# Key blocks of a small vision block: masked copies out of PSUM in place of DMA transfers, with scores and softmax one scan step earlier

**Profile.** How to read it: one execution, slowest core, us unless ns; L and a number is a source line. 1 busy time by engine, 2 the same in 40 slices (tenths; PEclk the granted TensorE clock), 3 DMA queues, 4 the chain that set the end, 5 groups by cost and what they waited for, 6 DMA issues and landing times.

```text
span 98.8 us, 2995 instructions
## 1 busy us (share of the span) xinstructions
PE 84.6 (86%) x1211; PEld 72.0 (73%) x1211; DVE 66.2 (67%) x176; ACT 47.9 (48%) x115; POOL 48.5 (49%) x69
## 2 busy tenths in 40 slices
PE   4977999887979977999999799999999999877500
PEld 2346899875868657879879589989999999845200
DVE  4847985768564645992637799599358698599520
ACT  0087750041355823899538366991737922333300
POOL 7702309702500599999960395978505336220310
PEclk9999999999999999999999999999999999999996
DMA  1999988999930362100000000000000000210011
GB/s 43 387 314 340 290 143 214 225 381 357 311 107 0 78 144 63 40 20 0 7 0 7 0 3 7 0 0 0 0 0 0 0 7 0 61 48 0 0 46 61
DMA packets 9581, 9.15 MB, mean 93 GB/s; under 512 B 3552, under 2 KB 8544, under 8 KB 9568
## 3 DMA queue, kind: packets, MB, share of 16 engines
q1 hardware_dynamic: 8032, 7.52, 27.0%
q10 hardware_dynamic: 1536, 1.44, 4.7%
HBM read 7.65 MB, written 0.52 MB: 83 GB/s over the span
## 4 chain that ended last, share of the span: by engine, by line
PE 37%; POOL 22%; DVE 16%; issue 9%; ACT 6%; DMA 5%; POOLq 1%; SPq 0%; DVEq 0%
PE bank L357 28%; PE bank L349 6%; POOL w_lo L1373 5%; DMA early<-in_x_dram 5%; POOL ternary_space L1405 5%; POOL hb_space L1460 3%; POOL w_lo L1412 3%; POOL rstd L1378 2%; DVE early L1180 2%; ACT early_r L800 2%; DVE early_r L992 1%; DVE stats L1034 1%; POOL fw_in L1452 1%; DVE h L1023 1%; ACT ff_space L294 1%
## 5 line engine op out<-in xcount | busy, mean ns | idle before, releaser
L357 PE MATMUL bank<-early_r 128*128 128x256 f32 x88 | 12.4, 289 | 1.0 <-DVE early_r L992 0.5
L357 PEld LDWEIGHTS bank<-early_r 128*128 128x128 f32 x88 | 11.0, 190 | 1.9 <-ACT early_r L948 1.2
L357 PE MATMUL bank<-late_r,w_hi 128*128 128x256 f32 x64 | 11.6, 285 | 0.0
L926 ACT ACTIVATE ff_space<-bank,b1c 128x256 f32<-128x256 f32 x16 | 8.0, 501 | 6.5 <-PE bank L357 6.5
L823 ACT ACTIVATE early<-turned_rows 128x64 f32<-128x64 f32 x16 | 4.1, 255 | 12.5 <-DVE turned_rows L1030 12.4
L357 PEld LDWEIGHTS bank<-late_r,w_hi 128*128 128x128 f32 x64 | 9.2, 188 | 0.4 <-issue 0.4
L1405 POOL TENSOR_SCALAR ternary_space<-fw_in,wsc 128x256 f32<-128x256 f32 x4 | 5.2, 1304 | 7.4 <-DVE wsc L1018 7.4
L1378 POOL TENSOR_TENSOR rstd<-var,neg_half 128x2 f32<-128x2 f32 (+1 forms) x5 | 3.9, 777 | 9.6 <-DVE var L1044 4.8
L357 PE MATMUL bank<-w_hi,early_r 128*128 128x256 f32 x40 | 8.3, 286 | 0.0
L349 PE MATMUL bank<-cst,early 128*128 128x128 f32 x44 | 7.3, 281 | 0.9 <-DVE early L1180 0.9
L349 PEld LDWEIGHTS bank<-cst,early 128*128 128x128 f32 x44 | 5.0, 142 | 3.5 <-issue 1.5
(11 more groups left out here) (159 smaller groups left out, 222.3 us busy)
## 6 DMA issues: line engine op xcount, KB each, us to landing
ff_space<-in_L_attn_W_dram SPq DMA_DIRECT2D x2, 1024.0 KB, 8.7
early<-in_x_dram SPq DMA_DIRECT2D x3, 512.0 KB, 7.3
early<-in_L_tok_W_dram ACTq DMA_DIRECT2D x3, 256.0 KB, 3.5
x<-in_L_tok_pos_emb_dram ACTq DMA_DIRECT2D x4, 128.0 KB, 8.8
blocks<-k_rows SPq DMA_DIRECT2D x4, 128.0 KB, 2.9
out_dram<-early SPq DMA_DIRECT2D x4, 128.0 KB
cst<-in_consts_dram SPq DMA_DIRECT2D x1, 456.0 KB, 4.4
a_in<-in_L_attn_A_dram SPq DMA_DIRECT2D x1, 256.0 KB, 10.0
```

Source lines behind the costliest of these rows:

```text
L357: ins = nc.tensor.matmul(dst, lhs[i][a], rhs[i][b], start=first and n == 0, stop=last and n == len(passes) - 1, skip_group_check=check)
L926: ins = nc.scalar.activation(dst, bank[j % 4][:, (j // 4) * D:(j // 4 + 1) * D], ACT.Gelu, bias=b1c[:, j:j + 1])
```

**Old kernel.**

- time, median of 3 runs: 101.12 us (101.07 to 101.36)
- profiled execution: its own time / its span: 100.61 us / 98.8 us
- PE busy: 84.6 us (86%)
- VectorE (DVE) busy: 66.2 us (67%)
- ScalarE (ACT) busy: 47.9 us (48%)
- GpSimd (POOL) busy: 48.5 us (49%)
- transfers `blocks<-k_rows`: 4, 128 KB, 2.9 us from issue to landing (median)

**Task.**

```python
q = (xn @ Wq).reshape(B, T, H, hd).transpose(0, 2, 1, 3)
kk = (xn @ Wk).reshape(B, T, 1, hd).transpose(0, 2, 1, 3)
vv = (xn @ Wv).reshape(B, T, 1, hd).transpose(0, 2, 1, 3)
att = jax.nn.softmax(q @ jnp.swapaxes(kk, -1, -2) / np.sqrt(hd), axis=-1)
attn_out = (att @ vv).transpose(0, 2, 1, 3).reshape(B, T, D) @ Wo
def step(h, xt):
    h = jnp.tanh(h @ A.T + xt @ Wb)
    y = h @ Wc + Dp * xt
    return (h, y)
_, ys = jax.lax.scan(step, h0, jnp.swapaxes(xn, 0, 1))
deep_out = attn_out + jnp.swapaxes(ys, 0, 1)
x2 = residual + deep_out * m + residual * skip_gate * (1.0 - m)
```

**Change tried.**

`k_rows` and its transfers go. ScalarE and VectorE each write two of the four row groups of `blocks` directly from PSUM bank 2, in two masked copies of 32 partitions by 512 columns for each group. In TensorE's program `scores`, `probs_to_keys` and `attend` move ahead by about one scan step; the matching parts of ScalarE's and VectorE's programs (maximum, shift, exponential, sums, ranking, copies) move with them. The numbers of all other operations stay.

```diff
-            sp.wait_ge(k_rows_ready, 2)
-            for g in range(HPC // 2):
-                place_keys(sp, g)
...
@@ scores @@
-                pe.wait_ge(k_placed, 16 * HPC // 2)
+                pe.wait_ge(keys_act, 4)
+                pe.wait_ge(keys_dve, 4)
...
@@ TensorE @@
+            scores(0)
             mix_states(0)
+            scan_step(6)
+            scores(1)
             mix_skip(0)
-            scan_step(6)
-            scores(0)
             scan_step(7)
-            scores(1)
+            mix_states(1)
             scan_step(8)
-            mix_states(1)
+            probs_to_keys(0)
+            mix_skip(1)
             scan_step(9)
-            mix_skip(1)
-            probs_to_keys(0)
+            probs_to_keys(1)
             scan_step(10)
-            probs_to_keys(1)
-            scan_step(11)
             mix_skip(2)
             mix_skip(3)
             attend(0)
-            scan_step(12)
+            scan_step(11)
             attend(1)
             heads_to_features(0)
+            scan_step(12)
             mix_states(2)
...
@@ ScalarE @@
-            act.wait_ge(k_done, 1)
-            act.wait_ge(mask_odd_ready, 1)
-            for odd in range(2):
-                nc.scalar.activation(k_rows[:, odd], bank[2][:, :], ACT.Copy,
-                                     scale=mask_odd[:, odd:odd + 1]).then_inc(k_rows_ready, 1)
+            def place_keys(g):
+                act.wait_ge(k_done, 1)
+                act.wait_ge(mask_odd_ready, 1)
+                act.wait_ge(zeros_dve, 1)
+                rows = slice(2 * g * HD, 2 * (g + 1) * HD)
+                for odd in range(2):
+                    nc.scalar.activation(blocks[rows, 2 * g + odd], bank[2][rows, :], ACT.Copy,
+                                         scale=mask_odd[rows, odd:odd + 1]).then_inc(keys_act, 1)
+
+            place_keys(0)
...
             tanh_step(4)
-            scores_by_batch()
+            place_keys(1)
             scaled_queries(1, 1)
             copy_after(vsd_done, 1, v_sd[:].rearrange("p n d -> p (n d)"), bank[3][:, :], vsd_ready)
             tanh_step(5)
+            scores_by_batch()
+            weights_hi(ld_w1, 32, [(w1_hi[:, 0], w1_in[:, 0])], w1_hi_ready)
+            exp_half(0)
             tanh_step(6)
-            weights_hi(ld_w1, 32, [(w1_hi[:, 0], w1_in[:, 0])], w1_hi_ready)
+            exp_half(1)
             tanh_step(7)
+            weights_hi(ld_w1, 32, [(w1_hi[:, 1], w1_in[:, 1])], w1_hi_ready)
+            tanh_step(8)
             mask_by_row()
-            exp_half(0)
-            tanh_step(8)
...
@@ VectorE @@
+            def place_keys(g):
+                dve.wait_ge(k_done, 1)
+                dve.wait_ge(zeros_pool, 1)
+                rows = slice(2 * g * HD, 2 * (g + 1) * HD)
+                for odd in range(2):
+                    nc.vector.tensor_scalar(blocks[rows, 2 * g + odd], bank[2][rows, :], mask_odd[rows, odd:odd + 1], None,
+                                            ALU.mult).then_inc(keys_dve, 1)
+
+            dve.wait_ge(mask_odd_ready, 1)
+            place_keys(2)
...
             turn(4)
+            place_keys(3)
             ternary_scales()
...
             step(nc.vector.tensor_tensor(gt[:], other, own, ALU.is_gt))
             n = step(nc.vector.tensor_tensor(eq[:], other, own, ALU.is_equal))
+            n_max0 = shift_max(0)
+            shift(0, n_max0)
             turn(6)
+            shift(1, shift_max(1))
+            turn(7)
+            n_sum0 = sums(0)
             after(n)
...
-            turn(7)
-            shift(0, shift_max(0))
             turn(8)
-            shift(1, shift_max(1))
+            n_sum1 = sums(1)
+            turn(9)
             dve.wait_ge(mask_rows_ready, 1)
...
-            turn(9)
-            n_sum0 = sums(0)
             turn(10)
-            n_sum1 = sums(1)
-
+            scale_heads(0, n_sum0)
             turn(11)
-            scale_heads(0, n_sum0)
+            scale_heads(1, n_sum1)
             turn(12)
-            scale_heads(1, n_sum1)
             heads(1)
```

More of the change, by code:

```diff
@@ L132, in vit_block @@
         repeat = sb("repeat", [P, NT, P])
-        k_rows = sb("k_rows", [P, 2, R])
-        warm = k_rows[:, 0]
+        warm = sb("warm", [P, R])[:, :]
         mask_odd = sb("mask_odd", [P, 2])
@@ L233, in vit_block @@
         repeat_ready = sem("repeat_ready")
-        k_done, k_rows_ready, k_placed = sem("k_done"), sem("k_rows_ready"), sem("k_placed")
+        k_done, keys_act, keys_dve = sem("k_done"), sem("keys_act"), sem("keys_dve")
         vsd_done, vsd_ready, v_placed = sem("vsd_done"), sem("vsd_ready"), sem("v_placed")
@@ L294, in group_patches @@
             return (engine.copy if engine is nc.scalar else engine.tensor_copy)(dst, src)
-        def place_keys(queue, g):
-            rows = slice(2 * g * HD, 2 * (g + 1) * HD)
-            queue.dma_start(blocks[rows, 2 * g:2 * g + 2], k_rows[rows]).then_inc(k_placed, 16)
         @block.sync
@@ L504, in spread_values @@
             def spread_values():
-                pe.wait_ge(k_rows_ready, 2)
                 pe.wait_ge(vm_ready, 1)
@@ L874, in _ @@
             tanh_step(5)
+            scores_by_batch()
+            weights_hi(ld_w1, 32, [(w1_hi[:, 0], w1_in[:, 0])], w1_hi_ready)
+            exp_half(0)
             tanh_step(6)
-            weights_hi(ld_w1, 32, [(w1_hi[:, 0], w1_in[:, 0])], w1_hi_ready)
+            exp_half(1)
             tanh_step(7)
+            weights_hi(ld_w1, 32, [(w1_hi[:, 1], w1_in[:, 1])], w1_hi_ready)
+            tanh_step(8)
             mask_by_row()
-            exp_half(0)
-            tanh_step(8)
-            weights_hi(ld_w1, 32, [(w1_hi[:, 1], w1_in[:, 1])], w1_hi_ready)
             def gated_rows(t):
@@ L884, in gated_rows @@
                 nc.scalar.activation(hc[:, t], h[:, t], ACT.Copy, scale=c_rows[:, t:t + 1]).then_inc(hc_ready, 1)
-            exp_half(1)
+            copy_after(pT_done, 1, pT[:, 0:512], bank[6][:, :], pT_ready)
             tanh_step(9)
+            copy_after(pT_done, 2, pT[:, 512:1024], bank[7][:, :], pT_ready)
             down_weights_hi(0)
-            copy_after(pT_done, 1, pT[:, 0:512], bank[6][:, :], pT_ready)
             tanh_step(10)
-            copy_after(pT_done, 2, pT[:, 512:1024], bank[7][:, :], pT_ready)
             gated_rows(0)
@@ L894, in _ @@
             tanh_step(11)
+            down_weights_hi(2)
             gated_rows(2)
-            gated_rows(3)
-            tanh_step(12)
-            down_weights_hi(2)
             def heads(n):
@@ L904, in _ @@
             heads(0)
+            tanh_step(12)
+            gated_rows(3)
             tanh_step(13)
```

**Predicted.** The prediction took TensorE to set the pace with its work unchanged: waits added of 0.5 + 0.6 + 0.9 + 1.0 = 3.0 us, less 1.2 us removed, made it 1.8 us slower, 102.9 us, range 101.3 to 104.0.

**After the run.** The kernel now needs 3.4% more time.

The changed kernel takes 103.94 us (median of 4, 103.42 to 104.51) against 101.09 us for the kernel before beside it (median of 4): 2.85 us slower by the medians, or 2.8%. The recorded ratio is 1.0343 (95% interval 1.0272 to 1.0415), which would be 3.5 us. Some executions of a kernel are in a slower state: ratios and intervals leave them out, medians do not, and the profiled execution of the kernel with the copies alone is one of them. The profiled execution of the changed kernel took 103.63 us with a span of 101.8 us.

What follows compares the result with a forecast made beforehand.

Steps and rivals of the forecast that it cites:

- the 1.2 us wait for the key transfers: TensorE's largest wait between 24 and 57 us, ahead of the first scores; forecast to be removed, 1.2 us.
- VectorE's copies at about 0.69 us: Four masked key copies added on VectorE, each priced at about 0.69 us, as a pass over one bank.
- ScalarE's as those over 128 partitions: ScalarE's copies go from two to four; fewer partitions were to take as long, 1.27 us for two.
- the value product: TensorE's spread_values: to start about 0.5 us late, as two VectorE copies precede the value mask and turn 4.
- the first scores: ScalarE's second key pair and last queries, behind tanh 4, ready near 35.4 us, about 0.6 us after TensorE wants them.
- scan step 7: Its tanh, behind reordered softmax and ranking, near 40.4 us; TensorE free near 39.5, so 0.9 us idle.
- the second `mix_states`: Directly behind scan step 7, it needs tanh 7, behind shift 1 and the second exponential: another 1.0 us wait.
- waits added less waits removed: Time rule for TensorE, whose work all stays: 3.0 us added, 1.2 us removed, net 1.8 us slower.

**Why the prediction was right in direction and short in size.**

**The main cause.** The new order of the work made the loss: it asks for keys, queries and tanh results before they are ready, and it puts the softmax ahead of the scan's turns (VectorE's transposes of scan results). The stretch from scan step 4 to the first mixed heads grew from 20.18 to 22.98 us. With the eight masked copies in place of the transfers and every program in the old order the time stayed as it was (ratio 0.998, interval 0.993 to 1.002; stretch 20.28 us). The copies were not free there: they took up VectorE's waits for scan results (3.2 us between 31 and 47 us before, 0.4 us with the copies alone), and still they held TensorE up by 1.28 us up to scan step 6; the wait for the transfers, which went, gave 1.35 us back. With all copies and TensorE's new order, but the softmax behind the old turns, the stretch was 21.52 us. So 1.24 us come with TensorE's new order, which asks for keys and queries right behind scan step 5 and for the second tanh sooner (ScalarE's later copies of the gate scores are in this figure). The last 1.46 us come with the softmax and ranking ahead of the turns on VectorE and ahead of the tanh on ScalarE, in queues that already held the copies, so that later scan steps came late.

The new order without VectorE's four copies cost 0.6% (stretch 21.03 us), though the transfers' wait was gone there as well. Together with the copies it cost 2.8% by the medians. The two prices nearly add up. An estimate from the distances from start to start has the copies in the old order at 0.10 + 1.35 = 1.45 us and the new order without VectorE's copies at 0.85 + 1.34 = 2.2 us. Their sum less the 1.35 us gained once is 2.3 us of the 2.80; about 0.5 us come only of both together.

**What held.** The prediction said that the 1.2 us wait for the key transfers would go; it went. It priced VectorE's copies at about 0.69 us and ScalarE's as those over 128 partitions (1.27 us a pair); they took 0.75 us each (1.41 and 1.43 us a pair) and 1.25 us a pair. It named four new waits of TensorE, and all four came: ahead of the value product (forecast 0.5, measured 0.49 us), the first scores (0.6, 0.38), scan step 7 (0.9, 1.13) and the second `mix_states` (1.0, 0.76). With a fifth that it did not name, 0.20 us ahead of scan step 10, behind a tanh that stood after a copy on ScalarE, the wait rows (the profile's lines for these waits) sum to 2.96 us, where it said 3.0.

**What failed: the step from waits to time.** The prediction set time equal to waits added less waits removed, 3.0 less 1.2, and so 1.8 us and 102.9 us. The waits had about the size that it gave them, but as time they cost more: the stretch grew by 2.80 us. Measured were 2.85 us by the medians; their 103.94 us lie just inside its range of 101.3 to 104.0, and the ratio of 1.0343 applied to 101.12 us gives 104.6 us, above it. A wait row starts when the last matmul has ended by the profile, but in an unbroken stream the next group starts before that. In the kernel before, `mix_skip(0)` and scan step 6:

```profile
35.37 0.68 PE L577 MATMUL bank<-early,xn_space 128*32 128x128 f32 x16
...
35.86 0.41 PE L459 MATMUL bank<-AT,early 128*32 128x64 f32 x16
```

The scan step starts 0.49 us after `mix_skip(0)`, though that is busy for 0.68. In the changed kernel `mix_skip(0)` starts at 39.07 and scan step 7 at 40.84, 1.77 us later: the gap costs 1.77 - 0.49 = 1.28 us, while its wait row says 1.13. The same from start to start, all through the stretch:

| groups on TensorE, to the start of the next | before, us | after, us | difference | wait row |
|---|---|---|---|---|
| queries(1,1), then the value product | 0.97 | 1.62 | +0.65 | 0.49 |
| scan step 5 and the first scores | 0.62 + 0.88 | 1.08 + 1.01 | +0.59 | 0.38 |
| mix_skip(0), then a scan step | 0.49 | 1.77 | +1.28 | 1.13 |
| scan step 7, then its follower | 0.48 | 1.46 | +0.98 | 0.76 |
| probs_to_keys(1), then a scan step | 0.58 | 0.86 | +0.28 | 0.20 |
| scan step 6, then scores (waited for transfers before) | 1.84 | 0.49 | -1.35 | 1.2 before |
| all other groups | 14.32 | 14.69 | +0.37 | none |
| sum | 20.18 | 22.98 | +2.80 | |

The five waits cost 3.78 us where their rows say 2.96, and the one removed was worth 1.35 where its row said 1.2. Of the last 0.37 us, 0.11 are the value product's own, behind its wait (1.06 us to the next group in place of 0.95); the rest is small and spread over groups that have other neighbours now. A scan step ahead of products of the form 128*128 takes 0.61 to 0.64 us from start to start, ahead of the form 128*32 0.48 to 0.52, in both traces. Scan steps 5 and 7 in the table have such other neighbours too: against a scan step with a follower of the same form their waits cost about 0.58 and 0.84 us, and the five together about 3.6 us. No run isolates these; they are read from the two traces.

**The wait ahead of scan step 7** was also mis-sized. The prediction had the tanh ready near 40.4 us; it was 40.8. The two comparisons of gate scores on VectorE took 0.96 us from the start of the first to the end of the second, in place of 0.71 before, and turn 5 began at 36.4 us where it said about 36.

**What the sum left out.** It added the copies' and the reordering's waits as if each had its own price. That holds for most of the loss, but not for all: VectorE's four copies are worth 1.95 us in the new order (22.98 less 21.03 us), while all eight cost about 1.45 us in the old.

**What stays open.** TensorE's new order with transfers in place of copies was not run, nor was a mixture in which ScalarE makes all the copies. No run takes the wait for the transfers away alone, so its 1.35 us are read from start to start. VectorE's wait of 1.03 us for ScalarE's copies of the gate scores, ahead of the comparisons and so of turn 6, was not taken away by itself.

**What to carry to other kernels.**

A swap that comes out even is not a sign that the new work is free: here the copies cost 1.28 us up to scan step 6, and a wait of 1.35 us that went away paid for them. Before you also move other work ahead of the steps that the critical chain needs, list what then stands in each engine's queue ahead of each such step. The busy share does not show it (VectorE was busy for 12.65 us of 13.8 with the copies alone and no loss, for 12.25 us in the changed kernel); whether that engine still waits for the chain, or the chain for it, does. Price a wait of TensorE by the distance from start to start of its groups with and without it; here each was about 0.1 to 0.2 us dearer than its wait row.

**What the runs showed of the hardware beyond what was expected.**

A masked copy of 32 partitions by 512 columns out of PSUM was hardly cheaper on ScalarE than one of 128: 0.675 us (median of four) against 0.687 us (median of two), and 1.25 us against 1.27 us for a pair. On VectorE it took 0.748 us; no run has one of 128 partitions there.

Small VectorE operations took much longer while GpSimd ran an operation on two tensors. The same two ranking operations, in the kernel before:

```profile
36.51 0.39 DVE L1140 TENSOR_TENSOR hb_space<-hb_space,cst 32x256 f32<-32x256 f32 x1
...
36.93 0.41 DVE L1141 TENSOR_TENSOR hb_space<-hb_space 32x256 f32<-32x256 f32 x1
```

and in the changed kernel, where GpSimd ran two-tensor operations at that time:

```profile
41.55 1.27 POOL L1460 TENSOR_TENSOR fw_in<-ternary_space 128x512 f32<-128x512 f32 x1
...
42.46 0.64 DVE L1153 TENSOR_TENSOR hb_space<-hb_space,cst 32x256 f32<-32x256 f32 x1
...
43.14 0.84 DVE L1154 TENSOR_TENSOR hb_space<-hb_space 32x256 f32<-32x256 f32 x1
```

In the run without the ranking, the one comparison left (32x16, 0.16 us in the other kernels) ran from 42.26 to 43.09 us, and GpSimd's operation ended at 43.07. The Trainium skill, SBUF — State Buffer, section "Who interferes with whom", says that VectorE and GpSimd share a pair of ports as an exclusive lock, that whoever comes second is blocked until the other's instruction ends, and that a VectorE instruction with two SBUF inputs contends with a GpSimd one that reads SBUF. These rows agree with it. Beside GpSimd's TENSOR_SCALAR operations (1.22 us each, one 1.55), on the other hand, the ranking operations before took only 0.37 to 0.41 us, and one comparison in the changed kernel 0.61 us, so there the measurement shows no block of VectorE for a whole instruction of GpSimd. What the 0.68 us more of these two operations cost the kernel was not isolated.
